# Cross-attention and LoRA feed-forward: GpSimd's first bias row waits for the landing of the last weight tile

### Which function is being tuned?

```python
def reference(x, ctx_4096, ...):
    # x: (2, 512, 1024) f32, ctx: (2, 1024, 1024) f32
    x = x + matmul(fake_quant(layernorm(x)), fake_quant(ctx))
    y = layernorm(x)
    gate = y @ gate_w.T                       # 8 experts, the top 2, softmax
    result = y @ base_w.T + base_b            # 1024 x 1024 weight, one bias row
    lora = 2.0 * sum_e w[e] * (y @ A[e].T) @ B[e].T      # rank 16 each
    return x + result + lora
```

### What does the change do?

GpSimd, before it issues the bias row of tile 0, waits for the semaphore of the last weight load as well. GpSimd issues in order, so the rows after it come later too if they would have come before that landing. The code that computes, and every other engine, is unchanged.

```diff
             def add_bias(t):
                 pool.wait_ge(y_ready, t + 1)
+                if t == 0:
+
+                    pool.wait_ge(w_in[KT - 1], 16)
                 pool.dma_start(x_sb[:, t, :], base_b.rearrange("(a d) -> a d", a=1).broadcast_to([P, D]),
                                accum_op=ALU.add).then_inc(bias_added[t], 16)
```

### What does the profiler show before the change?

One profiled execution on the slowest core, in us unless ns is written; L12 is line 12 of the kernel. 1 busy time (PEld: TensorE's weight loads), 2 busy tenths in 40 slices (PEclk: granted clock), 3 DMA queues, 4 the chain that ended last, 5 costly groups with the idle time before them and its releaser, 6 DMA issues.

```text
span 176.4 us, 2445 instructions
## 1 busy us (share of the span) xinstructions
PE 168.4 (95%) x854; PEld 123.5 (70%) x854; DVE 121.5 (69%) x313; ACT 72.6 (41%) x128; POOL 16.1 (9%) x33
## 2 busy tenths in 40 slices
PE   5999899997899999999999999999999999999992
PEld 2443345685788778876787668866778788898881
DVE  0997799999769999998949889531834487332051
ACT  2189797972490459554720454401141110110030
POOL 3014031110010000000310030300010001000000
PEclk9999999999999999999999999999999999999999
DMA  4999999999968107960199169997033305400033
GB/s 122 366 421 410 387 417 286 273 271 276 383 217 200 32 0 274 338 107 0 37 188 165 30 113 177 305 211 207 1 60 60 119 4 97 141 0 0 4 119 119
DMA packets 13739, 30.60 MB, mean 173 GB/s; under 512 B 5408, under 2 KB 5408, under 8 KB 13728
## 3 DMA queue, kind: packets, MB, share of 16 engines
q1 hardware_dynamic: 11568, 23.11, 38.4%
q0 software_dynamic: 2016, 7.34, 22.0%
q10 hardware_dynamic: 144, 0.00, 0.0%
HBM read 22.05 MB, written 4.19 MB: 149 GB/s over the span
## 4 chain that ended last, share of the span: by engine, by line
PE 72%; DMA 18%; SPq 4%; ACT 2%; POOL 1%; issue 1%; DVE 0%; POOLq 0%; ACTq 0%
PE ps_even L951 25%; PE ps_odd L951 21%; DMA w_raw<-in_w_t 13%; PE ps_att L897 8%; DMA ring<-in_ctx 5%; PE ps_g L933 5%; PE ps_t L878 3%; SPq L256 2%; PE ps_g L936 2%; ACT qc L371 1%; SPq L241 1%; PE ps_even L994 1%; PE ps_odd L994 1%; PE ps_even L993 1%; PE ps_even L992 1%; PE ps_odd L993 1%
## 5 line engine op out<-in xcount | busy, mean ns | idle before, releaser
L951 PE MATMUL ps_odd<-w_hi,yt 128*128 128x512 f32 x128 | 37.3, 402 | 1.7 <-ACT w_hi L409 1.7
L951 PE MATMUL ps_even<-w_hi,yt 128*128 128x512 f32 x128 | 38.0, 399 | 0.0
L951 PEld LDWEIGHTS ps_odd<-w_hi,yt 128*128 128x128 f32 x128 | 23.4, 188 | 7.4 <-ACT w_hi L409 2.4
L951 PEld LDWEIGHTS ps_even<-w_hi,yt 128*128 128x128 f32 x128 | 23.5, 188 | 5.0
L897 PE MATMUL ps_att<-c,c1t 128*128 128x512 f16 x96 | 23.9, 380 | 0.0
L655 DVE TENSOR_TENSOR yt<-ps_t,yt 128x512 fp32r<-128x512 f32 x15 | 10.3, 684 | 16.4 <-ACT yt L427 16.3
L951 PE MATMUL ps_even<-w_lo,yt 128*128 128x512 f32 x64 | 20.5, 393 | 0.0
L951 PE MATMUL ps_odd<-w_lo,yt 128*128 128x512 f32 x64 | 19.1, 393 | 0.0
L427 ACT ACTIVATE yt<-ps_t 128x512 fp32r<-128x512 f32 x15 | 8.9, 596 | 21.6 <-PE ps_t L878 19.5
L933 PE MATMUL ps_g<-ag,yt 128*128 128x272 f32 x64 | 16.3, 329 | 0.0
L897 PEld LDWEIGHTS ps_att<-c,c1t 128*128 128x128 f16 x96 | 8.8, 97 | 10.0 <-issue 1.1
(11 more groups left out here) (104 smaller groups left out, 249.6 us busy)
## 6 DMA issues: line engine op xcount, KB each, us to landing
ring<-in_ctx SPq DMA_DIRECT2D x12, 512.0 KB, 9.3
w_raw<-in_w_t SPq DMA_DIRECT2D x8, 512.0 KB, 11.0
x_sb<-in_base_b POOLq DMA_DIRECT2D x8, 512.0 KB, 7.3
out_x<-x_sb SPq DMA_DIRECT2D x16, 256.0 KB, 2.2
x_sb<-in_x SPq DMA_DIRECT2D x7, 512.0 KB, 6.8
x_sb<-zfix POOLq DMA_DIRECT2D x6, 512.0 KB, 9.2
x_sb<-in_ctx SPq DMA_DIRECT2D x4, 512.0 KB, 8.0
ag_raw<-in_ag_t SPq DMA_DIRECT2D x1, 544.0 KB, 6.7
```

What stands on the lines that cost most here:

```text
L951: pe.matmul(ffn_bank[t % 2][h][:, :], rows_of(part, t, k), w[:, k, h * HALF:(h + 1) * HALF], start=start, stop=False)
```

### How fast was the old version?

| | |
|---|---|
| time, median of 3 runs (lowest to highest) | 179.72 us (177.56 to 180.07) |
| the profiled execution, its span | 178.25 us, 176.4 us |
| TensorE busy | 168.4 us (95%) |
| VectorE, ScalarE, GpSimd busy | 121.5, 72.6, 16.1 us (69%, 41%, 9%) |
| software queue (GpSimd's issues): bytes, share of 16 engines | 7.34 MB, 22.0% |
| hardware queue (SyncE's issues): bytes, share of 16 engines | 23.11 MB, 38.4% |
| all DMA from 24 to 28 us, from 31 to 34 us, from 38 to 42 us | 391, 276, 280 GB/s |
| granted TensorE clock | 1.00 in every stretch |

### What happened to the run time?

The kernel now needs 1.4% less time.

The changed kernel took 176.56 us (median of 5 runs, 176.16 to 177.94), the kernel before beside it 179.73 us (5 runs, 177.56 to 183.49). The ratio is 0.986, with a 95% interval of 0.982 to 0.990: faster by 1.4%, about 2.5 us (0.014 x 179.73), and by at least 1.8 us at the other end of the interval. The run of 183.49 us belongs to a slow state and is left out of the ratio. The two medians lie further apart, by 3.2 us. Timed again later, beside other runs of the kernel before, the ratio was 0.9817 (0.975 to 0.988), which is about 3.3 us; by these two comparisons the size of the gain is known only to within a microsecond or so.

A forecast was written before the change was run, and what follows sets the result against it. The prediction took TensorE, with little slack, to be waiting for late weights. Of at most 1.17 + 0.48 = 1.65 us of idleness removed, it counted 1.3 us of gain: 178.4 us from 179.72, range 176.8 to 180.2 us.

The forecast's parts named there:

- The last weight lands some 3.8 us sooner: Weight loads, 37 to 45 us: 1 MB less at about 275 GB/s lets the last tile land at about 41 us.
- TensorE is rid of at most 1.65 us of idleness: Before two groups of w_hi matmuls, 31 to 46 us: idle 1.17 + 0.48 us goes once ScalarE stops waiting for weights.
- VectorE may keep some of it: From there to the end: most of 1.65 us arrives, nearly full VectorE may keep some; 1.3 us of gain counted.
- Bias row 0 has 20 us to spare: Issued at about 41 us, first needed when VectorE finishes tile 0 at 61.48 us; nothing is added there.
- The strongest way to a slower kernel: Both rows land after 61.5 us, holding up tile 0's finish and tile 2's PSUM banks: about 2 us, giving 181.7 us.
- Within 2%: Whole kernel: 178.4 us against 179.72; chance 0.92, against 0.05 for faster and 0.03 for slower by over 2%.

### Why was the prediction right on the mechanism and short on the size?

The main cause of the measured outcome: two accumulating bias transfers of 512 KB each, issued at 31.1 and 37.6 us, shared the DMA engines with the last two or three weight tiles, and TensorE stood still for those tiles. Held back until the last weight had landed, they set TensorE free 2.75 us sooner (31.12 against 28.37 us from the transposition of tile 0's y to VectorE's finish of tile 0, the mean over three traces of before and two of the change), and the kernel became faster, 176.56 against 179.73 us; the ratio is 0.986, and 0.982 when timed again. With both transfers left out altogether the kernel took 176.88 us; with both issued at their old times but one eighth as wide, 176.71 us; the change beside them, 176.72 us. So it is the bytes on the engines that cost, not GpSimd's issuing of them, and their new place costs nothing that can be seen; the timings could not show less than about 1 us.

- **The last weight lands some 3.8 us sooner.** The prediction divided 1 MB by the 275 GB/s that both queues moved together. The time came out near it: 4.3 us in the means, from 14.1 to 9.8 us after the transposition of tile 0, and 3.25 us between the first two traces. The bytes were right: from the transposition to the last weight the software queue moved 1.84 MB before and 0.87 MB after. That the rate fitted is partly luck, as 275 GB/s is that of both queues mixed. The software queue alone took 69.2% of the engines' time over 13.3 us for its 1.84 MB, so the 0.97 MB less stand for about 4.8 us of all 16 engines (an estimate from these figures). Part of that was not turned to use: both queues together filled 93% of the engines' time from the transposition to the last weight in the changed kernel, against 105% before.
- **TensorE is rid of at most 1.65 us of idleness.** Right in kind, but "at most" was wrong: this is the mis-sized term of the sum. "At most" was read from one trace, and that trace was of one of the quicker executions (178.25 us, where the median was 179.72). Two further traces of the same kernel showed 3.17 and 2.20 us. The bracketed idle time is moreover not the whole price of a stop. It counts from the modelled end of the group before, and such ends reach into the next group: in the changed kernel traced again, where TensorE made no stop, the w_hi group at 41.45 us began 0.43 us after a group that the profile shows as 0.61 us long. Against that trace the first trace of before finished tile 0 2.16 us later, with 1.65 us in brackets at two stops, and the change's first trace 0.43 us later, with 0.22 us at one stop. The difference is the 1.73 us between the two first traces, 0.3 us more than the brackets give. A stop thus cost 0.2 to 0.3 us beyond its bracket.
- **VectorE may keep some of it.** The prediction took 1.65 down to 1.3 us for this. No loss can be seen: from the first finish to the end every trace took 114.9 to 115.7 us, with before and change mixed. The measured gain was about 2.5 us by the first ratio, nearly twice 1.3. The median of 176.56 us lies just under the range's lower end of 176.8 us; by the ratio, 0.986 x 179.72 = 177.2 us, it is inside.
- **Bias row 0 has 20 us to spare.** Right: it was issued at 42.7 and needed at 60.7 us, 18 us later, and by about 55 us both rows had landed. The strongest way to a slower kernel, a late landing that holds up tile 0's finish, did not occur.
- **Within 2%.** Right by the ratio of 0.986, but not by a safe margin: the interval's end at 0.982 comes close, and the second comparison, 0.9817 with an interval from 0.975 to 0.988, reaches past 2%. That it fell within 2% is partly luck, given that the idle time was put too low.

How the cost divides between the two rows was read from one trace. With row 1 alone held back the kernel took 178.49 us, ratio 0.9948 (0.991 to 0.999), and ScalarE still waited 2.26 us for weight k = 6. The stretch to the first finish was 30.15 us, against 31.12 before and 28.37 with both rows held: row 1 is worth about 0.97 of the 2.75 us, and row 0 by subtraction the other 1.78. That is an estimate, as the traces of before differ by 1.9 us among themselves, and row 0 alone was never held back. Without row 1 the tile k = 7 was rounded 1.59 us behind k = 6, in place of 3.59 us in the first trace of before. Not all of those 2 us count, because TensorE has other products between those of k = 6 and k = 7 and works on them while k = 7 is still on its way.

### What carries over to other kernels?

Look at what shares the DMA engines with the transfer that a critical engine waits for, and give every other transfer the latest start that its own consumer allows; here a transfer with 20 us of slack was taking engine time from one with none. Price such a fix from several traces of the kernel before, aligned at the last event ahead of the disputed stretch: whole spans hid it (176.4 and 176.1 us), since one execution can reach that stretch a microsecond later than another. Add 0.2 to 0.3 us for each stop of TensorE to the idle time in brackets, as measured here.

### What did the hardware show unexpectedly?

An accumulating transfer costs the engines more than its bytes say. From 37 to 45 us in the kernel before, the software queue's 303 packets took 68.3% of the 16 engines' time and the loads' 302 packets 36.5%, for 1.09 and 1.11 MB: about 1.9 times as much per packet (68.3 / 303 over 36.5 / 302). The loads' own packets were no dearer for the company: 0.155 us of one engine each there, and 0.157 us in the changed kernel (75.0% and 610 packets in the same 8 us). All traffic together fell to 275 GB/s there; from 24 to 28 us, with loads alone, it ran at 391 GB/s. What an engine does in the extra time no trace here shows.

The Trainium skill, in "Collectives: The Full Stack", section "Stop ④ — SDMA + CCE: where bytes move and the add happens", counts an adding transfer as one that reads two sources and writes one. That no run here shows directly; the ratio of 1.9 would go with it.

A small transfer in the software queue can come late all the same. The narrow row of 64 KB, issued at 31.77 us, took 9.1 us to land. Two zero-point corrections of 512 KB stood ahead of it, issued at 25.3 and 26.7 us, which landed 10.1 and 12.5 us after issue, the later one at about 39.2 us. The second narrow row, issued at 38.30 us when these were nearly done, took 5.6 us.

TensorE's mean granted clock was 0.99 or lower in 25 of 54 executions of the kernel before, and 0.997 or higher in the other 29. It was 0.997 or higher in all 17 of the changed kernel and of the kernels with the two rows left out or narrow. With only row 1 held back it was 0.99 in 2 of 12. In which stretch the clock fell, and whether TensorE's standstill at the weights brought it down, stays open: no profiled execution of the kernel before was one of them. It may have added to the measured gain, but doesn't make it: on the chip that ran both, the executions of before at the higher clock had a median of 179.7 us (11 executions), those of the change and of the kernels with the rows out or narrow 176.8 us (12), still 2.9 us apart.
